# Decoder layer on one core: in self-attention's static TensorE order, scores rank ahead of maxima when both can begin

## The diff under test

The two ranks in the list of choices are exchanged. An item that can begin earlier still goes first; where a score and an item of the ring (a maximum, the turned rows or the output) can begin at the same simulated time, the score is now put first. A value product keeps the last rank. The set of instructions, their sizes and their buffers stay as they are; the order of PE changes, and with it the places of ScalarE's and VectorE's work in their own lists.

```diff
@@ -503,12 +503,12 @@
                 k, pair = score // 2, score % 2
                 ci = self.steps[k][0]
                 if ci in rows_ready and k <= value + self.SLOTS - 1:
-                    choices.append((max(pe, pair_free[pair], rows_ready[ci]), 1, "score"))
+                    choices.append((max(pe, pair_free[pair], rows_ready[ci]), 0, "score"))
             if head:
                 ready = max(pe, bank_free[ring_n % self.RING])
                 if head[0] == "out":
                     ready = max(ready, copied[head[1]])
-                choices.append((ready, 0, "ring"))
+                choices.append((ready, 1, "ring"))
             if value < len(self.steps) and (value, 1) in exp_end:
```

## The computation

```python
x = x + _L0_attn_ref(_layernorm(x, axis=-1), w_qkv, w_out, b_out)
...
att = jnp.einsum('bhqd,bhkd->bhqk', q, k) * D ** (-0.5)
att = jnp.where(causal[None, None], att, jnp.float32(-jnp.inf))
att = jax.nn.softmax(att, axis=-1)
out = jnp.einsum('bhqk,bhkd->bhqd', att, v)
out = out.transpose(0, 2, 1, 3).reshape(B, T, C)
return jnp.einsum('btc,oc->bto', out, w_out) + b_out
```

## The kernel as it stood

| | before |
|---|---|
| median of 3 runs | 1215.03 us (1211.34 to 1215.83) |
| profiled execution: its own time, its span | 1218.63 us, 1216.8 us |
| PE busy | 1084.0 us (89%) |
| VectorE (DVE) busy | 783.6 us (64%) |
| ScalarE (ACT) busy | 674.7 us (55%) |
| GpSimd (POOL) busy | 261.3 us (21%) |
| mean granted TensorE clock | 0.915 of full |

### Profiler output for the unedited kernel

The page is one execution under the profiler, slowest core; times in us unless marked ns, Lnnn a source line. Parts: engine busy times, 40 slices in busy tenths (PEclk is TensorE's granted clock), DMA queues, the critical chain, the costliest instruction groups (busy, mean ns, idle before and its releaser), DMA issues. The chain is left out here.

```text
span 1216.8 us, 18378 instructions
## 1 busy us (share of the span) xinstructions
PE 1084.0 (89%) x6617; PEld 630.9 (52%) x6617; DVE 783.6 (64%) x1814; ACT 674.7 (55%) x828; POOL 261.3 (21%) x297
## 2 busy tenths in 40 slices
PE   6889999999999999864799999797549999999997
PEld 4654443444444344354699999695433344343443
DVE  5669898888888888259555565475953344344443
ACT  4641476667766677643233333223137888878884
POOL 0001010011111111344400000215503443444443
PEclk9876699999999999887799999896559999999998
DMA  3000000000000000041100000004455455546542
GB/s 106 1 9 1 1 1 1 2 2 2 2 1 2 1 3 2 2 137 57 46 0 0 0 0 0 11 1 114 99 128 124 105 115 126 125 104 147 113 105 69
DMA packets 24619, 56.71 MB, mean 47 GB/s; under 512 B 4990, under 2 KB 15870, under 8 KB 20350
## 3 DMA queue, kind: packets, MB, share of 16 engines
q1 hardware_dynamic: 24544, 55.74, 18.7%
HBM read 46.02 MB, written 3.15 MB: 40 GB/s over the span
## 5 line engine op out<-in xcount | busy, mean ns | idle before, releaser
L713 ACT ACTIVATE att_prob<-att_banks 128x1024 f32<-128x1024 f32 (+3 forms) x320 | 270.5, 897 | 166.7 <-PE att_banks L671 165.5
L1667 ACT ACTIVATE ffn_hid<-ffn_banks 128x1024 f32<-128x1024 f32 x256 | 243.0, 1028 | 52.0 <-PE ffn_banks L1620 52.0
L735 DVE TENSOR_REDUCE att_pmax<-att_banks 128x1 f32<-128x512 f32 x384 | 242.3, 683 | 26.8 <-PE att_banks L649 25.7
L649 PE MATMUL att_banks<-keep_kst,keep_qst 62*128 62x512 f32 (+3 forms) x640 | 219.3, 482 | 10.9 <-DVE att_pmax L739 3.6
L649 PEld LDWEIGHTS att_banks<-keep_kst,keep_qst 62*128 62x128 f32 x640 | 102.2, 198 | 178.6 <-DVE att_pmax L735 106.5
L1681 DVE SCALAR_TENSOR_TENSOR keep_v<-ffn_banks,keep_b,keep_attn 128x512 f32<-128x512 f32 x128 | 96.1, 751 | 147.6 <-PE ffn_banks L1628 128.1
L1611 POOL TENSOR_TENSOR keep_v<-keep_v 128x512 f32<-128x512 f32 x96 | 123.4, 1286 | 211.7 <-DVE keep_v L1681 207.1
L1620 PE MATMUL ffn_banks<-keep_stack,keep_w 98*128 98x512 f32 x512 | 154.1, 424 | 9.9 <-ACT ffn_hid L1667 6.7
L685 PE MATMUL att_banks<-att_prob,keep_vh 128*32 128x512 f32 (+3 forms) x1280 | 153.9, 555 | 0.1
L671 PE MATMUL att_banks<-keep_qst,keep_kst 64*128 64x512 f32 (+3 forms) x640 | 148.0, 404 | 5.5 <-ACT att_prob L713 5.4
L640 POOL TENSOR_SCALAR_AFFINE_SELECT att_prob<-att_prob 128x256 f32<-128x256 f32 x128 | 51.3, 406 | 459.1 <-ACT att_prob L713 457.8
(11 more groups left out here) (225 smaller groups left out, 1566.8 us busy)
## 6 DMA issues: line engine op xcount, KB each, us to landing
keep_attn<-scratch_gates SPq DMA_DIRECT2D x128, 256.0 KB, 4.7
keep_stack<-route_th SPq DMA_DIRECT2D x32, 128.0 KB, 2.4
keep_attn<-in_x SPq DMA_DIRECT2D x4, 512.0 KB, 7.7
keep_x<-in_x SPq DMA_DIRECT2D x4, 512.0 KB, 7.6
keep_stack<-route_tl SPq DMA_DIRECT2D x16, 128.0 KB, 2.3
out<-keep_x SPq DMA_DIRECT2D x4, 512.0 KB, 6.3
keep_wf<-in_ctx SPq DMA_DIRECT2D x1, 1664.0 KB, 7.2
keep_wf<-in_ctxT SPq DMA_DIRECT2D x1, 1602.0 KB, 9.9
```

The costliest lines, as they stand in the source:

```text
L649: return pe.matmul(banks[:, bank, 0:width], qst[rows, at(query(g, h, qb * P), P)], kst[rows, at(key(g, h, c * CH), width)], start=True, st ...
L713: act.activation(prob[:, k % plan.SLOTS, heads, off:CH], banks[:, 2 * pair:2 * pair + 2, off:CH], ACT.Exp, scale=SCALE).then_inc(exp_done, 1)
L735: return dve.tensor_reduce(out, banks[:, bank, 0:width], AX.X, ALU.max)
L1667: act.activation(hid[:, first:first + len(own), :], banks[:, A + UB * (j % AS):A + UB * (j % AS) + len(own), :], ACT.Gelu).then_inc(gelu_d ...
```

## Forecast, written ahead of the run

The prediction took TensorE to bound the kernel where the change acts. A 1.6 us gain in the tail and a 2.5 us loss from VectorE's waits summed to +1 us: 1216 us, range 1204 to 1229 us.

## Timing with the edit

New time over old: 1.0155, so slower.

The changed kernel takes 1232.3 us (median of 4 runs, 1231.3 to 1236.4) against 1215.43 us of the kernel before: slower, ratio 1.0155 (95% interval 1.0126 to 1.0185), some 17 us. That is clear of the noise, though under the 2% from which a kernel is counted as slower here. The profiled execution has a span of 1230.9 us, 14.1 us more than before. The number of instructions (18378) and the work are the same; PE is busy 1089.7 us, VectorE 785.6 us, ScalarE 676.2 us, each within 6 us of before. So nothing was added: time was lost between the instructions, and in the speed of PE.

A forecast was written before the change was run, and what follows sets the result against it.

The forecast's parts named there:

- value products still come last and the four slots tie scores to them: TensorE's list: value products stay last and slots tie scores to them, so long-run TensorE shares should hardly move; no time counted.
- the sum: Whole kernel: 1.6 us won in the tail against 2.5 us lost to VectorE waits, +1 us, giving 1216 us.
- one or two maxima and one pair to change places: Behind a value product: the score goes before one or two maxima; ScalarE's work 0.4 us earlier, VectorE's 0.5 us later.
- scores which catch up with the maxima: Start of each of 16 chunks: scores wait for rows, 1 us each, 1231 us; chance of slower overall 0.30.
- VectorE starves a little more, for 2.5 us: VectorE's waits for maxima: half of 77 grow by 0.1 us, 4 us, partly hidden by TensorE, say 2.5 us.
- TensorE binds, busy 38.99 of 40 us: Between 200 and 240 us: TensorE limits at full clock, with VectorE busy 35.49 us and ScalarE 26.97 us.
- the tail behind the maxima gets shorter and 1.6 us are won: After the maxima end: 10 us of tail move into the saturated part, at 0.97 instead of 0.81, winning 1.6 us.
- ScalarE gets its work earlier, which may win 10 us: ScalarE's 96 us of waits: earlier scores give back a tenth, 10 us, 1205 us; chance of faster overall 0.23.

## Afterwards

### Why the prediction was wrong

The kernel was predicted at 1216 us, from 1204 to 1229, most likely the same; it takes 1232.3 us, 17 us slower. TensorE's list holds three kinds of work: maxima, which VectorE takes out of a ring of three banks; score pairs, which ScalarE takes into one of four slots; and a value product at the end of each step, which frees the slot. The scores of a chunk need all of its maxima.

**The main cause.** Exchanging the two ranks changed more than the order: the build-time simulation now hands out three maxima per step instead of four. The scores of a chunk then finish before the maxima of the next are complete, and at the seams between chunks TensorE is left with nothing but maxima and the small products around them, which go at VectorE's pace while ScalarE stands idle (7.1 us at the first); its clock falls to half there and stays so while the scores resume, six times between 160 and 480 us. With these shares kept and the local order put back (maxima first behind nearly every value product) the kernel still took 1229.8 us, 16 us more than the kernel before beside it; with the new rule kept but scores held to the pace of the next chunk's maxima it took 1210.8 us, 0.2% less than before the change (interval 0.9960 to 0.9997).

**Why the share fell.** It can be followed in the constants of the simulation. Behind a value product the old list had three maxima and then two score pairs; a 512-wide maximum costs TensorE 199 ns there and VectorE 602, one score pair costs TensorE 256. By the end of the pairs, at 1.1 us, the first bank of the ring was back (0.2 + 0.06 + 0.6 + 0.06 = 0.9 us), and a fourth maximum could begin at once. With the pairs first, the three maxima end at that same 1.1 us, but the first of them ended only at 0.7, so its bank returns at 1.4 us. A value product that is ready at 1.1 us can begin 0.3 us earlier, and it is taken. This part is read from the code and agrees with the two lists; no run changed a constant of it.

**The step that failed: that value products still come last and the four slots tie scores to them, so that TensorE's shares hardly move.** The rank decides only among items that can begin at the same time. A value product that can begin earlier than a maximum goes first whatever its rank, and moving the maxima back by two pairs makes exactly that case: four maxima per step became three, and the run-ahead for which the sum held nothing cost some 16 of the 17 us. The prediction also had the place too small: it took one or two maxima and one pair to change places, where the list has three maxima and two pairs.

**That scores which catch up with the maxima would stand at the start of each of 16 chunks, at 1 us each, 1231 us: the right mechanism, but named only as a rival.** That its time is so near is luck. It was at hand in the list: only three maxima lay between the turned rows and the last score of the chunk in front, and one maximum less in most of 16 steps took eleven away. The time came from fewer places than the 16 assumed, at more than 1 us each, and about half of it from the clock, which the prediction left out.

**The clock.** In the changed kernel the granted clock between 160 and 480 us, by stretches of 40 us, was 0.87, 0.87, 0.87, 1.00, 0.91, 0.87, 0.83 and 1.00. As it is either 0.50 or 1.00, the missing 0.78 of a stretch mean 0.78 x 40 / 0.5 = 62 us at 1.2 instead of 2.4 GHz; before it was 3 us. In the 2 us ahead of each of the six falls (174 to 176, 222 to 224, 266 to 268, 341 to 343, 372 to 374 and 406 to 408 us) TensorE was busy 0.94 to 1.70 us with 5 to 11 matmuls, where the same kernel has 14 to 23 in each 2 us from 160 to 172 us; the work there is mostly maxima, the turned rows and the output, with waits for VectorE. Two further products behind each maximum of the six long stretches, 112 in all, held the clock at the five of them where it had fallen and brought the kernel from 1232.3 to 1223.5 us. The products themselves can only have cost time, so the clock accounts for some 9 of the 17 us or more. The Trainium skill, "TensorE: Matmul & The Clock Gate", Part 1, says that the clock gate has two levels, 1.2 and 2.4 GHz, and that "the default state is throttled, and activity releases the throttle". The trace agrees on the levels, 0.50 and 1.00, and on the release: at the first place the clock was back at 1.00 at about 186 us, after scores and value products had resumed. The busy share alone doesn't show the level: from 176 to 180 us TensorE was at 0.50 and busy 3.80 of 4 us, with seven matmuls, each at VectorE's pace.

**That VectorE starves a little more, for 2.5 us: wrong in size, and in what it hangs on.** VectorE's waits for maxima between 160 and 480 us rose by 21 us, from 33 to 54. With four maxima per step, one pair of scores moved ahead of three of them made the kernel 1231.7 us, beside 1216.2 before, and both pairs 1265.0 us, beside 1213.8: VectorE's wait per step went from 0.22 to 0.46 and 0.69 us, and each pair adds 0.24 us to a step of 2.7 us, which VectorE's four reductions (2.48 us) nearly fill. Those two kernels kept the shares and the lists of VectorE and ScalarE of the kernel before. The prediction had the wait partly hidden by TensorE; it isn't, since the fourth maximum waits for a bank, and the value product and the next scores wait behind it in TensorE's list. In the changed kernel, with three maxima per step, the local order costs some 2.5 us (1232.3 against 1229.8 us with maxima first), which isn't clear of the noise: the loss went into the shares instead. That this is the 2.5 us of the sum is luck, since the sum was for a kernel whose shares stay.

**That TensorE binds, busy 38.99 of 40 us: only half right.** With both pairs moved ahead, a lone 512-wide maximum shows 0.49 us of busy time and three in a row 0.63 together; the fourth maximum of each step of the kernel before also stands alone between two other kinds and shows 0.49. So a part of the 97%, how large wasn't measured, is the ends of single matmuls, and VectorE's loop was almost as tight (2.48 of 2.70 us). That fits a delay of VectorE that wasn't covered.

**That the tail behind the maxima gets shorter and 1.6 us are won: right in direction; the gain itself wasn't separated.** From the last turned rows to the last output copy the kernel before took 27.2 us (496.4 to 523.6), the changed one 14.9 us (528.1 to 543.0). That isn't 12.3 us saved: the list has 46 items behind the last rows before and 28 now, so most of it is work that was done earlier, and the last rows came 31.7 us later. TensorE's idle time in the tail went from 4.0 us (busy 23.24 of 27.2) to 2.5 us (12.36 of 14.9), near the 1.6 us, and its clock from 0.87 to 1.00. With scores held to the pace of the next chunk's maxima the tail is the same 14.9 us and begins at 502.5 us, and the last copy comes at 517.4 us, 6.2 us sooner than before in the profiled executions (the medians are 3 us apart).

**That ScalarE gets its work earlier, which may win 10 us: no.** Its waits for scores over all of self-attention were 165.5 us before and 163.5 after, and the kernel got slower. Between 160 and 480 us they were 96.0 and 94.0 us, 80.6 with scores held to the pace of the maxima and 87.8 with the added products.

**Open.** The profiled executions differ by 14.1 us in span but by 19.4 us at the last output copy of self-attention; behind it the kernel before takes 693.2 us and the changed one 687.9. The code there is the same, and the profiled execution of before was 3 us above its median. Why the rest differs wasn't looked into. How the 10 us that the kernel with added products still loses divide between the wait in the stretches, the local order and the products wasn't measured either.

### What to carry to other kernels

A tie-break in a greedy scheduler also changes how often each kind of work is chosen; before predicting, count the items of each kind per period in both lists, and where a pipeline between stages hands over, count how many items of lead are left. When one engine serves two consumers, find the tighter one's period and its waits per step: what is moved ahead of its work is paid in full once its buffers (here three banks for four tiles) can't bridge it. If the new rule is wanted, pace it by the progress of what the next stage needs.

### What the runs showed of the hardware that wasn't expected

At the first of the six places the clock fell to 0.50 at about 176 us, after 2 us in which TensorE was busy 1.58 us with six matmuls. It then stayed at 0.50 while the profile called TensorE 95% busy (3.80 of 4 us, 176 to 180 us), with seven matmuls at VectorE's pace, and was still below full (0.73) from 184 to 188 us, when TensorE was busy 4.00 of 4 us with dense work again. Adding 112 products whose results nobody reads was worth 9 us of 1232.
